# Hidden units of an expert block turned by transposing transfers instead of TensorE, with the down product two blocks later

### Which function is being tuned?

```python
logits = x @ router_w + router_b
top_v, top_i = jax.lax.top_k(softmax(logits), 2)      # weights normed to a sum of 1
gate = jnp.einsum('td,edi->eti', x, gate_w) + gate_b[:, None, :]
up = jnp.einsum('td,edi->eti', x, up_w) + up_b[:, None, :]
h = jax.nn.silu(gate) * up                             # 512 hidden units
expert_out = jnp.einsum('eti,eid->etd', h, down_w) + down_b[:, None, :]
y = jnp.einsum('te,etd->td', weights, expert_out)
t = t + y
```

### What does the change do?

- The hidden units are split into the high and low fp16 part where they lie, in SBUF. SyncE turns each part with a transposing transfer from SBUF to SBUF, two for every block but the last. The last block is still turned by TensorE.
- TensorE's down of a block comes two blocks after its gate and up (before: one block after). ScalarE's and VectorE's orders follow. The gathers run five blocks ahead of the scatters (before: three).
- VectorE loads the expert's number of a block into one of four registers ahead of its use; TensorE has four in place of two.
- Empty slots of even and of odd blocks have 128 spare rows each, and a block without real tokens no longer waits for the blocks without real tokens ahead of it.

```diff
-SLOTS = P
-BLOCKS = (TOKENS * TOP_K + EXPERTS * (SLOTS - 1)) // SLOTS
+SLOT = P
+SLOTS = 2 * SLOT
+BLOCKS = (TOKENS * TOP_K + EXPERTS * (SLOT - 1)) // SLOT
...
-        h_hi = two(qe_words, 0, FF // 2, fp16, 4)
-        h_lo = two(qe_words, 512, FF // 2, fp16, 4)
+        t_hi, t_lo = ([qe_words[:, 512 * i + 256 * k:512 * i + 256 * (k + 1)].bitcast(fp16)
+                       .rearrange("p (c t) -> p c t", c=4) for i in range(2)] for k in range(2))
+        h_hi, h_lo = ([qe_words[:, 1024 + 512 * i + 256 * k:1024 + 512 * i + 256 * (k + 1)].bitcast(fp16)
+                       for i in range(2)] for k in range(2))
...
+        pad_rows = att_t[:, 336:336 + BLOCKS]
...
+            def turn_hidden(b):
+                if b >= 2:
+                    sp.wait_ge(s["y_ps"], b - 1)
+                sp.wait_ge(s["hh_ready"], b + 1)
+                sp.dma_start_transpose(t_hi[b % 2], h_hi[b % 2]).then_inc(s[f"th_in{b % 2}"], 16)
+                sp.wait_ge(s["hl_ready"], b + 1)
+                sp.dma_start_transpose(t_lo[b % 2], h_lo[b % 2]).then_inc(s[f"tl_in{b % 2}"], 16)
+            for b in range(BLOCKS - 1):
+                turn_hidden(b)
...
-            for b in range(3):
+            for b in range(5):
                 gather(b)
             for b in range(BLOCKS):
-                if b + 3 < BLOCKS:
-                    gather(b + 3)
+                if b + 5 < BLOCKS:
+                    gather(b + 5)
                 if b == 0:
...
-            def hidden_turned(b, par, first=False):
-                pe.wait_ge(s["h_ready"], b + 1)
-                if not first:
-                    pe.wait_ge(s["hl_ready"], b)
-                for c in range(4):
-                    mm = pe.transpose(HT[:, P * c:P * c + P], h_sb[par][:, P * c:P * c + P], ident[:])
-                mm.then_inc(s["ht_ps"], 1)
-            def down(b, par, e, first=False):
-                pe.wait_ge(s["hh_ready"], b + 1)
+            def down(turn, par, e, first=False, last=False):
+                b = 2 * turn + par
+                if last:
+                    pe.wait_ge(s["hh_ready"], b + 1)
+                else:
+                    pe.wait_ge(s[f"th_in{par}"], 16 * (turn + 1))
                 if not first:
                     pe.wait_ge(s["yadd_ready"], b)
                 n = 0
-                for hs, w in ((h_hi, 0), (h_hi, 1), (h_lo, 0)):
-                    if hs is h_lo:
-                        pe.wait_ge(s["hl_ready"], b + 1)
+                for hs, w in ((t_hi, 0), (t_hi, 1), (t_lo, 0)):
+                    if hs is t_lo:
+                        if last:
+                            pe.wait_ge(s["hl_ready"], b + 1)
+                        else:
+                            pe.wait_ge(s[f"tl_in{par}"], 16 * (turn + 1))
                     for c in range(4):
                         mm = pe.matmul(YB[:, 0:L_COL], hs[par][:, c, :],
                                        w_exp[:, w * W_EXP + 2 * W_PIECE + c * L_COL:][:, bass.ds(e, L_COL)],
...
                         n += 1
                 mm.then_inc(s["y_ps"], 1)
 
-            def pe_block(turn, par, first=False, more=2):
-                b = 2 * turn + par
-                if more >= 1:
-                    e1 = weights_of(1 - par)
-                    hidden(b + 1, 1 - par, 0, e1, first=first)
-                hidden_turned(b, par, first=first)
-                if more >= 1:
-                    hidden(b + 1, 1 - par, 1, e1, first=first)
-                e0 = weights_of(par)
-                if more >= 2:
-                    load_expert(b + 2, par)
-                    tokens_in(turn + 1, par)
-                down(b, par, e0, first=first)
+            def pe_block(turn, k, first=False, more=True):
+                n, par = 2 * turn + k % 2, k % 2
+                e1 = weights_of(k)
+                hidden(n, par, 0, e1)
+                if more:
+                    tokens_in(turn + par, 1 - par)
+                    load_expert(n + 1, (k + 1) % 4)
+                hidden(n, par, 1, e1)
+                down(turn - 1, par, weights_of((k + 2) % 4), first=first)
 
             pe.wait_ge(s["tables_ready"], 1)
-            load_expert(0, 0)
-            load_expert(1, 1)
+            for b in range(3):
+                load_expert(b, b)
             tokens_in(0, 0, first=True)
             keep_warm(4)
             e0 = weights_of(0)
             hidden(0, 0, 0, e0, first=True)
             tokens_in(0, 1)
             hidden(0, 0, 1, e0, first=True)
-            pe_block(0, 0, first=True)
-            with pe.Fori(0, BODY) as i:
-                pe_block(2 * i, 1)
-                pe_block(2 * i + 1, 0)
-                pe_block(2 * i + 1, 1)
-                pe_block(2 * i + 2, 0)
-            pe_block(2 * BODY, 1, more=1)
-            pe_block(2 * BODY + 1, 0, more=0)
+            e0 = weights_of(1)
+            hidden(1, 1, 0, e0, first=True)
+            tokens_in(1, 0)
+            hidden(1, 1, 1, e0, first=True)
+            pe_block(1, 2, first=True)
+            pe_block(1, 3)
+            pe_block(2, 0)
+            pe_block(2, 1)
+            with pe.Fori(0, BODY - 1) as i:
+                pe_block(2 * i + 3, 2)
+                pe_block(2 * i + 3, 3)
+                pe_block(2 * i + 4, 0)
+                pe_block(2 * i + 4, 1)
+            pe_block(BLOCKS // 2, 2, more=False)
+            down(BLOCKS // 2 - 1, 1, weights_of(1))
+            pe.wait_ge(s["h_ready"], BLOCKS)
+            for c in range(4):
+                mm = pe.transpose(HT[:, P * c:P * c + P], h_sb[0][:, P * c:P * c + P], ident[:])
+            mm.then_inc(s["ht_ps"], 1)
+            down(BLOCKS // 2, 0, weights_of(2), last=True)
...
-            def hidden_high(b, par, first=False):
-                act.wait_ge(s["ht_ps"], b + 1)
-                act.activation(h_hi[par], bank[5][:].rearrange("p (c t) -> p c t", c=4),
-                               ACT.Copy).then_inc(s["hh_ready"], 1)
-            def weigh(b, par, first=False):
+            def hidden_high(b):
+                par = b % 2
+                if b == BLOCKS - 1:
+                    act.wait_ge(s["ht_ps"], 1)
+                    act.wait_ge(s["y_ps"], b - 1)
+                    act.activation(t_hi[par], bank[5][:].rearrange("p (c t) -> p c t", c=4),
+                                   ACT.Copy).then_inc(s["hh_ready"], 1)
+                    return
+                act.wait_ge(s["h_ready"], b + 1)
+                if b >= 2:
+                    act.wait_ge(s[f"th_in{par}"], 16 * (b // 2))
+                act.activation(h_hi[par], h_sb[par], ACT.Copy).then_inc(s["hh_ready"], 1)
+            def weigh(b):
+                par = b % 2
                 act.wait_ge(s["yadd_ready"], b + 1)
                 if b >= 2:
-                    act.wait_ge(s[f"y_landed{b % 2}"], 16 * (b // 2))
+                    act.wait_ge(s[f"y_landed{par}"], 16 * (b // 2))
                 act.activation(yw[par], y_sum[par], ACT.Copy, scale=t_weight[:, bass.ds(b, 1)])\
                     .then_inc(s["y_ready"], 1)
-            def act_block(b, par, first=False, more=2):
-                hidden_high(b, par, first=first)
-                if more >= 1:
-                    silu(b + 1, 1 - par, first=first)
-                if more >= 2:
-                    tokens_high(b + 2, par)
-                weigh(b, par, first=first)
 
             tokens_high(0, 0, first=True)
             tokens_high(1, 1, first=True)
             silu(0, 0, first=True)
-            act_block(0, 0, first=True)
-            for b in range(1, BLOCKS - 2):
-                act_block(b, b % 2)
-            act_block(BLOCKS - 2, 1, more=1)
-            act_block(BLOCKS - 1, 0, more=0)
+            for n in range(1, BLOCKS):
+                hidden_high(n - 1)
+                if n >= 3:
+                    weigh(n - 3)
+                if n + 1 < BLOCKS:
+                    tokens_high(n + 1, (n + 1) % 2)
+                silu(n, n % 2, first=(n == 1))
+            weigh(BLOCKS - 3)
+            hidden_high(BLOCKS - 1)
+            weigh(BLOCKS - 2)
+            weigh(BLOCKS - 1)
...
-            step(dve.tensor_scalar(spare_row, spare_row, float(TOKENS + 1), None, ALU.add))
+            for i in range(2):
+                at = pad_rows[:, i:BLOCKS:2]
+                step(dve.tensor_scalar(at, spare_row.broadcast_to(at.shape), float(TOKENS + 1 + SLOT * i), None, ALU.add))
...
-            step(dve.tensor_scalar(empty, tok, 0.0, spare_row, ALU.is_equal, ALU.mult))
+            step(dve.scalar_tensor_tensor(out=empty, in0=tok, scalar=0.0, in1=pad_rows, op0=ALU.is_equal, op1=ALU.mult))
...
-            step(dve.tensor_scalar(past, iota_f[:, 0:BLOCKS], r_cum[:, EXPERTS - 1:EXPERTS], 0.0, ALU.subtract, ALU.max))
             for i in range(2):
-                step(dve.scalar_tensor_tensor(out=ints, in0=before_e, scalar=1.0 - i, in1=past,
-                                              op0=ALU.add, op1=ALU.add))
```

(107 more changed lines are left out.)

### What did one profiled run look like?

The page is one execution under the profiler, slowest core; times in us unless marked ns, Lnnn a source line. Parts: engine busy times, 40 slices in busy tenths (PEclk is TensorE's granted clock), DMA queues, the critical chain, the costliest instruction groups (busy, mean ns, idle before and its releaser), DMA issues.

```text
span 380.6 us, 11216 instructions
## 1 busy us (share of the span) xinstructions
PE 306.0 (80%) x3934; PEld 195.2 (51%) x3935; DVE 285.0 (75%) x570; ACT 198.0 (52%) x333; POOL 209.8 (55%) x182
## 2 busy tenths in 40 slices
PE   0596859798777659344989999999999999999970
PEld 0296425455445333112456666666666666666640
DVE  3888776989999987788377777777777777777750
ACT  0177788989999743720034444444444444444430
POOL 2732214788888892558315555555555656555431
PEclk9988965989999989956899999999999999999995
DMA  7350102454554472796403333433333333333421
GB/s 187 65 170 0 59 0 59 140 167 143 193 169 139 162 213 61 214 272 251 152 16 56 57 55 58 60 62 56 66 58 54 57 55 55 55 56 57 58 37 14
DMA packets 25419, 36.71 MB, mean 96 GB/s; under 512 B 4560, under 2 KB 18000, under 8 KB 24624
## 3 DMA queue, kind: packets, MB, share of 16 engines
q1 hardware_dynamic: 17136, 26.00, 22.1%
q0 software_dynamic: 7488, 10.23, 17.1%
q10 hardware_dynamic: 768, 0.14, 0.3%
HBM read 25.35 MB, written 9.44 MB: 91 GB/s over the span
## 4 chain that ended last, share of the span: by engine, by line
PE 55%; ACT 11%; DVE 10%; issue 7%; POOL 6%; DMA 6%; POOLq 1%; ACTq 0%; SPq 0%; DVEq 0%
PE bank L835 23%; PE bank L858 11%; PE bank L846 4%; ACT kq L1004 3%; PE bank L659 3%; PE bank L568 3%; DVE maxes L1266 2%; PE bank L532 2%; PE bank L823 2%; POOL v_t L484 2%; PE bank L742 2%; DMA out_dram<-w_stage,gate 2%; ACT v_t L975 2%; DMA token_rows<-z_stack 2%; DVE s_exp L1275 2%
## 5 line engine op out<-in xcount | busy, mean ns | idle before, releaser
L835 PE MATMUL bank<-w_exp,w_stage 128*128 x468 | 113.7, 379 | 0.2 <-DVE w_stage L1467 0.2
L514 POOL DMA_INDIRECT out_dram<-w_stage,gate x39 | 61.8, 1585 | 76.0 <-ACT w_stage L1101 73.2
L835 PEld LDWEIGHTS bank<-w_exp,w_stage 128*128 128x128 f16 x468 | 45.6, 97 | 39.5 <-issue 1.1
L858 PE MATMUL bank<-w_exp,kq 128*128 x468 | 57.8, 273 | 1.0 <-ACT kq L1093 1.0
L1101 ACT ACTIVATE w_stage<-w_stage,gate 128x256 f32<-128x256 f32 x39 | 19.8, 508 | 62.4 <-DVE w_stage L1499 62.4
L1477 DVE TENSOR_TENSOR v_t<-bank,x_rows 128x512 f32<-128x512 f32 x39 | 27.0, 692 | 32.3 <-PE bank L835 32.2
L858 PEld LDWEIGHTS bank<-w_exp,kq 128*128 128x128 f16 x468 | 45.4, 98 | 6.9 <-issue 1.2
L500 POOL DMA_INDIRECT w_stage<-token_rows,gate x39 | 38.7, 992 | 18.4 <-PE bank L823 14.7
L414 POOL TENSOR_TENSOR w_exp<-w_stage,w_exp 128x1024 f16<-128x1024 f32 x16 | 34.1, 2135 | 12.2 <-ACT w_exp L1015 12.2
L1093 ACT ACTIVATE kq<-bank 128x512 f16<-128x512 f32 x39 | 23.3, 597 | 23.8 <-PE bank L846 23.8
L1082 ACT ACTIVATE w_stage<-bank 128x256 f16<-128x256 f32 x39 | 15.0, 384 | 39.8 <-PE bank L823 39.8
(11 more groups left out here) (249 smaller groups left out, 556.6 us busy)
## 6 DMA issues: line engine op xcount, KB each, us to landing
w_stage<-in_L_ffn_gate_w_dram SPq DMA_DIRECT2D x8, 512.0 KB, 3.9
w_stage<-in_L_ffn_up_w_dram SPq DMA_DIRECT2D x8, 512.0 KB, 3.5
w_stage<-in_L_ffn_down_w_dram SPq DMA_DIRECT2D x8, 512.0 KB, 3.5
x_rows<-in_x_dram SPq DMA_DIRECT2D x8, 256.0 KB, 6.4
out_dram<-x_rows SPq DMA_DIRECT2D x4, 512.0 KB, 6.1
token_rows<-z_stack SPq DMA_DIRECT2D x4, 512.0 KB, 6.0
x_rows<-in_L_ffn_gate_b_dram SPq DMA_DIRECT2D x1, 2048.0 KB, 11.7
z_stack<-in_L_ffn_up_b_dram SPq DMA_DIRECT2D x2, 1024.0 KB, 6.8
```

The source lines that it names most:

```text
L514: pool.indirect_dma_start(out, bass.IndirectOffsetOnAxis(t_scatter[:, b:b + 1], 0), yw[b % 2], None, compute_op=ALU.add).then_inc(s[f"y_la ...
L835: mm = pe.matmul(GU[par][k][:], xs[par][:, c, :], w_exp[:, w * W_EXP + k * W_PIECE + c * FF:][:, bass.ds(e, FF)], start=(n == 0), stop=(n ...
L858: mm = pe.matmul(YB[:, 0:L_COL], hs[par][:, c, :], w_exp[:, w * W_EXP + 2 * W_PIECE + c * L_COL:][:, bass.ds(e, L_COL)], start=(n == 0), s ...
```

### How long did it take before?

| | before |
|---|---|
| time, median (lowest to highest) | 381.95 us (381.38 to 383.0) |
| the profiled execution's own time | 382.4 us |
| its span | 380.6 us |
| PE busy | 306.0 us (80%) |
| DVE busy | 285.0 us (75%) |
| ACT busy | 198.0 us (52%) |
| POOL busy | 209.8 us (55%) |
| mean granted TensorE clock | 0.926 |
| chain that ended last, PE's share | 55% |

### Did it help?

The edit saved 3.8% of the run time.

The changed kernel takes 366.8 us (364.94 to 369.31) against 381.66 us before, a ratio of 0.9615 (95% interval 0.9582 to 0.9649): 14.9 us faster. The profiled execution took 369.31 us, the slowest of the four, with a span of 367.5 us.

A forecast was written before the change was run, and what follows sets the result against it. The prediction took TensorE to bound the kernel in the expert stage, at 4.57 us a block. From 382 us it took 16.7 for the transposes and 1.3 for the last scatter, added 2, and forecast 366 us, range 361 to 388.

The forecast's parts named there:

- The main step: Expert stage: four transposes leave TensorE in 38 of the 39 blocks, the period going from 4.57 to 4.13 us.
- the main term: Expert stage: 38 blocks at 0.44 us of transposes taken off TensorE, 16.7 us, all on the path.
- the first blocks: Start of the expert stage: first down waits about 1.5 us, partly returned by two blocks without a wait for hidden units.
- The term of 16.7 us: Expert stage: 38 x 0.44 us of transposes off TensorE, if the rest keeps a period of 4.13 us.
- Each transfer has about 6 us from its data to its use, and lands in 3 to 5.: SyncE's queue: two 128 KB transfers a block, estimated to land in 3 to 5 us, fit the 6 us before down.
- The feared case: Expert stage: two transposing transfers need more than 4.57 us of the engines; at 5.2 us a block, about 406 us.
- The strongest opposing case: Transposing transfers slower than plain ones, two needing over 4.57 us; about 406 us at 5.2 a block; slower in all 0.26.
- VectorE keeps six operations a block, and they still fit.: Expert stage: VectorE, busy 14.93 of 20 us before, still fits its six operations in the shorter period.
- The last scatter goes 1.3 us earlier.: End of the run: last scatter, if only pad rows, no longer held by the scatter before it, 1.3 us gained.
- Down of block 37 waits for its turned units, 1.5 us.: End of the expert stage: down of block 37 waits for its turned units one block early, costing about 1.5 us.
- The first down waits about as long.: Start of the expert stage: the first down waits about as long as block 37's down, about 1.5 us.
- The sum: Whole kernel: 382 - 16.7 - 1.3 + 2 = 366 us.

The follow-up runs named there:

- the first trace: Profiled execution of the changed kernel in its first measurement, against the kernel before: it took 369.31 us; the kernel's time is 366.8 us, ratio 0.9615.
- a second trace: Changed kernel run again unaltered, on the chip of the next three experiments: 367.47 us, ratio 0.963 to the kernel before.

### Why was the prediction right, and where its terms were not?

The prediction was 366 us and the kernel takes 366.8 us, 14.9 us less than before where 16 was forecast. The main step held. That the number came so near is in part luck: the main term and the gain at the last scatter fell short by 2.3 and 1.1 us, and the first blocks, forecast at a cost of about 0.5 us, gained 1.6.

**The main cause.** TensorE is full in the steady part of the expert stage, 20.00 of 20 us before and after. Taking four fp32 transposes of a block out of it shortens the period from 4.57 to 4.12 us, by 0.45 us where the transposes held it for 0.44. With TensorE turning again and all else as changed the kernel took 382.76 us, 1.0042 of the kernel before, at a period of 4.56 us. So the transposes off TensorE are what all of the gain passes through; the deeper order, the registers and the spare rows without it gain nothing.

**The term of 16.7 us** (38 blocks at 0.44 us). Between the first gate products of blocks 0 and 38 lie 173.89 us before and 157.87 us in the changed kernel (in an execution whose stage starts where it did before): 16.0 us less. The first two blocks gave 1.6 of them (8.73 against 7.14 us), since they no longer wait for hidden units. The other 36 gave 14.4 us where 36 x 0.44 is 15.8: early on, the second and third scatter each wait for the one before to land, gathers queue behind them, and TensorE waits for a gather, with 0.49 us more at the next product:

```profile
213.66 0.44 PE L841 MATMUL bank<-ident,w_stage 128*128 128x128 f32 x2 [0.68 <-DMA w_stage<-token_rows,gate]
```

Two later blocks, at 279 and 296 us, take 4.50 and 4.63 us in this trace, each soon after a scatter ahead of which GpSimd stood idle (2.96 and 2.49 us); that these belong together is argued and not shown.

**"Each transfer has about 6 us from its data to its use, and lands in 3 to 5."** Right. A transfer issued at 303.15 us is first used 5.7 us later, by the down product:

```profile
308.88 1.36 PE L876 MATMUL bank<-w_exp,kq 128*128 x11
```

Those of the low part land after 2.5 to 4.1 us. In the steady stage TensorE waits for none. Down one block earlier would leave 5.7 - 4.1 = 1.6 us, less than the shortest landing, so by this estimate the order two blocks deep is needed; that was not run. There is little to spare: a third transfer a block brought the DMA share from 0.73 to 1.05 and took about half of the gain (374.2 us). The feared case, transfers that set the period, came with four a block, 411.9 us, and then by the issue of SyncE's queue (5.3 us for four) and not by the engines. The strongest opposing case had two transfers need more than 4.57 us of the engines; they need 2 x 0.68 = 1.4 us. They do run slower than the queue's plain traffic (195 against 309 GB/s), but plain packets of their size, 256 bytes, take the same 18 ns.

**"VectorE keeps six operations a block, and they still fit."** True only because VectorE now takes the expert numbers from registers, a part of the change that the prediction gave no term. With a value load ahead of each use, two a block as before, the kernel took 373.23 us, 5.8 us more. Each load shows as about 0.3 us of issue ahead of the next operation, and VectorE had only 0.7 us of waits in a block of 4.12 us. In the kernel before, one load of a block lay in a wait of 0.87 us for TensorE, and the other ran while VectorE's earlier operations still executed. Busy time doesn't show them, and the sum by busy time missed them.

**"The last scatter goes 1.3 us earlier."** Mis-sized, and for another reason. Even by the rows of before it was 1.0 us: a scatter that waits only for its data starts 0.3 us after it (367.67 to 367.98), not at once. From TensorE's end to the last scatter it is 2.2 us in place of 2.4: 0.2 us gained. The last blocks' downs now come closer together, so the scatter before the last is itself held by a landing (3.07 us idle), and the last follows right behind. With the waiting rule of before put back (a block without real tokens waits for those ahead of it) the kernel took 370.29 against 367.47 us, and the last scatter started 4.35 us after its neighbour in place of 1.85. The rule is worth 2.5 to 2.8 us in the new order, which its own crowding had made.

**"Down of block 37 waits for its turned units, 1.5 us."** The size was right, the cause was not. From the last gate product to TensorE's end it is 9.8 us in place of 8.1, 1.7 us more. Only 0.2 us of it is a wait for a transfer. The order two blocks deep leaves one more down, 1.5 us, behind the last up product, and 0.9 us is a wait for VectorE to clear the down bank; against that stand the four transposes, 0.4 us, and 0.5 us of other waits that are gone. The downs of the last two blocks:

```profile
350.73 1.18 PE L876 MATMUL bank<-w_exp,kq 128*128 x8 [0.89 <-DVE w_stage L1547]
352.14 0.61 PE L876 MATMUL bank<-w_exp,kq 128*128 x4 [0.23 <-DMA kq<-kq]
...
353.98 1.60 PE L876 MATMUL bank<-w_exp,kq 128*128 x12 [0.79 <-ACT kq L1123]
```

**"The first down waits about as long."** It waits for nothing in the two traces of the changed kernel (with the old waiting rule put back it waited 0.99 us in one execution): its transfers were issued by 195.28 and 196.64 us and TensorE reached it at 199.86 us, in the first trace. What TensorE waits for there is the third block's low token part from VectorE, 1.36 us.

**The sum.** Measured from trace to trace: -16.0 for the blocks, +1.7 for the tail, -0.2 for the last scatter, -0.1 for start and end: -14.6 us of span, 380.6 to 366.0.

### What carries over to other kernels?

When one engine is full for a stage, work moved off it pays its whole time, but only as far as the second-fullest engine lets the period go. Before counting, look at that engine's timeline for small issues that a wait or a running operation now hides: here two value loads a block of about 0.3 us were free at 4.57 us in the old order and cost 5.8 us in all at 4.12 in the new one. Price the issue of a transfer as well as its bytes: with four a block the queue that issued them, not the engines that carried them, set the pace. Then count what the deeper order leaves behind the last block, and which transfers land one behind another there.

### What did the runs show of the hardware?

- A transposing transfer of 128 x 512 fp16 values within SBUF takes 1.19 to 1.27 us of SyncE's queue and 0.68 us of all 16 DMA engines (195 GB/s; 0.75 us in a second trace), and those of the low part land after 2.5 to 4.1 us at a DMA share of about 0.7. Its packets of 256 bytes take 18 ns in the median, as 640 plain ones of that size do.
- Four such transfers a block, issued without a break, take 5.3 us of SyncE's queue, gaps included.
- The DMA engines begin to delay others before the sum of shares says so: two transfers a block at 0.73 left gathers and scatters in time but for a few blocks, and a third, about 0.17 of the engines by that price, brought the share to 1.05, as each transfer then took 0.84 us in place of 0.68; landings rose from 3.4 to 4.3 us and TensorE waited.
- A value load of VectorE from SBUF delays the next operation by 0.27 to 0.38 us in the block shown, when it can start only after a wait that ends late; loads that lie in a wait or beside a running operation leave no gap.
